# Chunks of 8 row pairs, 7 for two images, and the first convolution of the next chunk issued after the second of a chunk

### What is the reference?

```python
# x: [32, 64, 56, 56] float32
x = x + relu(bn2(conv3x3(relu(bn1(conv3x3(gn(x), w1))), w2)) + gn(x))   # gn: group norm, 32 groups
t = x.reshape(B, C, H * W).transpose(0, 2, 1)                           # tokens
t = t + sparse_attn(ln(t), k, v)          # in the kernel: one row vector per kv head, `att`
Wx = bn(einsum('bti,hi->bth', ln(t), W))  # batch statistics over all tokens
y = scan(lambda y, wx_t: sigmoid(wx_t + y @ V.T), over the 3136 tokens of each image)
return from_tokens(t + y)
```

### Which lines change?

A chunk has 8 row pairs (448 columns), and 7 chunks cover two images, so there are 112; the fourth of the seven takes the last four row pairs of one image and the first four of the next. Operations with a factor per image or per head are split there. The operands of two images stand in one array with a gap row between them. On TensorE the order in a turn becomes: V of k-2, second convolution of k, first convolution of k+1, D of k-1, U of k-2. The reciprocal is taken in place. Of the 16 slots of states, 5 instead of 7 stay out of the loop's buffers and are fetched back during it. The orders on ScalarE, GpSimd and VectorE stay the same but for the group norm's events.

```diff
-CPI = 4
-CP = PAIRS // CPI
+CPT = 7
+CP = 2 * PAIRS // CPT
-ODD_START = [0, CP + 1, 2 * CP + 1, 3 * CP + 1]
-ODD_COUNT = [CP + 1, CP, CP, CP]
+ODD_START = [0, 9, 17, 25, 34, 42, 50]
+ODD_COUNT = [9, 8, 8, 9, 8, 8, 8]
...
+UNITS_X = [(0, 8), (8, 16), (16, 24), (24, 28), (28, 32), (32, 40), (40, 48), (48, 56)]
+UNITS_AT = [(3,), (4, 5), (6,), (7,), (0,), (1,), (2,)]
-SLOTS_A = 7
+SLOTS_A = 5
...
         def odd_parts(c):
 
             a, b = ODD_START[c], ODD_START[c] + ODD_COUNT[c]
-            if c == 0:
-                return [(slice(C, P), 0, 1), (slice(0, P), 1, b)]
-            if c == CPI - 1:
-                return [(slice(0, P), a, b - 1), (slice(0, C), b - 1, b)]
-            return [(slice(0, P), a, b)]
+            cuts = sorted({a, b} | {r for edge in (0, PAIRS, PAIRS + 1, H_ROWS - 1) for r in (edge, edge + 1) if a < r < b})
+            parts = []
+            for lo, hi in zip(cuts, cuts[1:]):
+                top, bottom = lo in (0, PAIRS + 1), lo in (PAIRS, H_ROWS - 1)
+                parts.append((slice(C, P) if top else slice(0, C) if bottom else slice(0, P), lo, hi))
+            return parts
...
             def conv1(it, k):
-                g, c = it * SLOTS + k, k % CPI
-                image = it * UNROLL + k // CPI
-                pe.wait_ge(xn_l, image * CPI + min(c + 2, CPI))
+                g, c = it * SLOTS + k, k % CPT
+                pair = it * (UNROLL // 2) + k // CPT
+                first, count = ODD_START[c], ODD_COUNT[c]
+                pe.wait_ge(xn_l, pair * len(UNITS_X) + UNITS_NEEDED[c])
                 need(pe, h_h, g - 1)
...
             def turn(it, last):
                 for k in range(SLOTS + (DRAIN if last else 0)):
-                    g, c = it * SLOTS + k, k % CPI
-                    pair = gn_pair(it, k, last) if k < SLOTS else None
-                    if k + 1 < SLOTS or not last:
-                        conv1(it, k + 1)
-                    if pair and c == 1:
-                        group_mean(*pair)
+                    g = it * SLOTS + k
+                    event = gn_event(it, k, last) if k < SLOTS else None
+                    if event:
+                        group_mean(*event)
                     if began(it, k, V_LAG) and k - V_LAG < SLOTS:
                         pe.wait_ge(sq_l, g - 1)
                         need(pe, sd_done, g - 2)
...
                     if k < SLOTS:
                         pe.wait_ge(h_l, g + 1)
                         need(pe, s_done, g - 1)
-                        conv(ps2[k % 2], h_hi, h_lo, 1, c * CP, CP, 0).then_inc(c2_done, 1)
+                        conv2(k).then_inc(c2_done, 1)
+                    if k + 1 < SLOTS or not last:
+                        conv1(it, k + 1)
                     if began(it, k, T_LAG) and k - T_LAG < SLOTS:
                         pe.wait_ge(t_l, g)
                         need(pe, sq_h, g - 1)
...
-                        dve.reciprocal(rs_t[:, k % 2, :], sd_t[:, k % 2, :]).then_inc(rs_done, 1)
+                        dve.reciprocal(sd_t[:, k % 2, :], sd_t[:, k % 2, :]).then_inc(rs_done, 1)
```

### Where does the old version spend its time?

The page is one execution under the profiler, slowest core; times in us unless marked ns, Lnnn a source line. Parts: engine busy times, 40 slices in busy tenths (PEclk is TensorE's granted clock), DMA queues, the critical chain, the costliest instruction groups (busy, mean ns, idle before and its releaser), DMA issues.

```text
span 1244.4 us, 20116 instructions
## 1 busy us (share of the span) xinstructions
PE 1177.2 (95%) x6145; PEld 1112.0 (89%) x6145; DVE 1040.8 (84%) x1372; ACT 703.8 (57%) x1441; POOL 637.4 (51%) x562
## 2 busy tenths in 40 slices
PE   5999999999999999999999999999999997999870
PEld 4999999999999999999999999999999996665540
DVE  5688888888888888888888888888889888998768
ACT  3555666555666555665555555555656553776530
POOL 3455555454545455545454545455545451059991
PEclk9999999999999999999999999999999998999885
DMA  9243444444444444444545454545452327939997
GB/s 144 50 75 70 79 71 76 76 76 75 77 77 77 77 77 77 77 77 77 128 77 124 78 126 80 118 82 117 81 121 56 95 57 248 334 116 367 420 393 307
DMA packets 363183, 156.03 MB, mean 125 GB/s; under 512 B 351712, under 2 KB 352640, under 8 KB 361088
## 3 DMA queue, kind: packets, MB, share of 16 engines
q1 hardware_dynamic: 362016, 154.96, 51.7%
q10 hardware_dynamic: 1120, 0.50, 0.2%
HBM read 78.35 MB, written 77.07 MB: 125 GB/s over the span
## 4 chain that ended last, share of the span: by engine, by line
PE 86%; DVE 4%; POOL 4%; ACT 2%; DMA 2%; issue 1%; SPq 0%; DVEq 0%; ACTq 0%
PE bank L516 68%; PE bank L602 5%; PE bank L539 2%; PE bank L550 2%; PE bank L556 2%; PE bank L549 2%; PE bank L540 2%; PE bank L554 2%; PE bank L555 2%; POOL wxB L798 1%; POOL wxA L798 1%; DVE wxB L995 1%; DMA wxB<-wx_scratch 1%; ACT wxB L719 1%; POOL extra L798 1%
## 5 line engine op out<-in xcount | busy, mean ns | idle before, releaser
L516 PE MATMUL bank<-operands 128*128 128x392 f32 (+2 forms) x4608 | 891.9, 347 | 1.3 <-POOL operands L744 1.3
L516 PEld LDWEIGHTS bank<-operands 128*128 128x128 f32 x4608 | 842.7, 188 | 8.8 <-issue 1.9
L948 DVE RECIPROCAL extra<-extra 128x392 f32<-128x392 f32 x128 | 332.2, 2595 | 106.8 <-ACT extra L694 106.4
L759 POOL TENSOR_TENSOR operands<-extra,operands 128x392 fp32r<-128x392 f32 x128 | 138.8, 1084 | 305.2 <-ACT operands L677 305.2
L666 ACT ACTIVATE work<-bank,extra 64x56 f32<-64x56 f32 (+2 forms) x192 | 110.3, 574 | 164.1 <-PE bank L516 163.6
L759 POOL TENSOR_TENSOR operands<-work,operands 128x392 fp32r<-128x392 f32 x128 | 132.3, 1033 | 114.6 <-DVE operands L913 114.6
L677 ACT ACTIVATE extra<-bank 128x392 f32<-128x392 f32 x128 | 63.6, 497 | 207.6 <-PE bank L550 207.6
L751 POOL TENSOR_TENSOR operands<-work,operands 128x392 fp32r<-128x392 f32 (+1 forms) x128 | 126.6, 989 | 90.4 <-ACT operands L666 88.9
L929 DVE BATCH_NORM_STATS2 extra<-work 128x392 f32 (+1 forms) x128 | 117.2, 916 | 14.1 <-DVE work L922 11.1
L744 POOL TENSOR_TENSOR operands<-work,operands 128x392 fp32r<-128x392 f32 x128 | 120.6, 965 | 12.0 <-ACT operands L650 12.0
L908 DVE SCALAR_TENSOR_TENSOR work<-extra,work 128x392 f32<-128x392 f32 x128 | 106.6, 833 | 13.3 <-DVE extra L901 10.6
(11 more groups left out here) (103 smaller groups left out, 1162.6 us busy)
## 6 DMA issues: line engine op xcount, KB each, us to landing
work<-x SPq DMA_DIRECT2D x64, 392.0 KB, 6.3
t_scratch<-work SPq DMA_DIRECT2D x256, 98.0 KB, 2.4
wx_scratch<-work SPq DMA_DIRECT2D x64, 392.0 KB, 5.8
wxB<-wx_scratch SPq DMA_DIRECT2D x9, 1568.0 KB, 13.2
wxA<-wx_scratch SPq DMA_DIRECT2D x7, 1568.0 KB, 9.1
wxB<-t_scratch SPq DMA_DIRECT2D x14, 784.0 KB, 10.8
wxA<-t_scratch SPq DMA_DIRECT2D x14, 784.0 KB, 9.0
out<-wxB SPq DMA_DIRECT2D x14, 784.0 KB, 7.2
```

Source lines behind the costliest of these rows:

```text
L516: mm = pe.matmul(o[:, a - first:b - first, :], wk[:, n_conv, half, blk, dx, :], src[:, rows, dx:dx + W], start=(n == 0), stop=(n == last))
L759: pool.tensor_tensor(lo[:, n, :], whole[:, n, :], f32(hi[:, n, :]), ALU.subtract).then_inc(signal, 1)
L948: dve.reciprocal(rs_t[:, k % 2, :], sd_t[:, k % 2, :]).then_inc(rs_done, 1)
```

### How long did it take before?

| | |
|---|---|
| time, median of 3 runs | 1247.75 us (1246.55 to 1247.86) |
| the profiled execution | 1246.26 us, span 1244.4 us |
| TensorE busy (its weight loads) | 1177.2 us, 95% (1112.0 us) |
| VectorE, ScalarE, GpSimd busy | 1040.8, 703.8, 637.4 us |
| from 400 to 700 us: TensorE, VectorE, ScalarE, GpSimd busy | 300.00, 256.40, 174.75, 149.69 us |
| granted clock of TensorE from 40 to 1000 us, from 1080 us to the end | 1.00, 0.86 |
| ScalarE's evacuation, 64x56 and 128x392 | 0.39 and 0.68 us |

### What was expected?

The prediction took TensorE to bound the loop, with at most 1011 us of matmuls before and after. About 1248 us, plus 370 of waiting, plus 40 at image borders, less 7 saved, gave 1650 us, range 1580 to 1760.

### Did it help?

Slower: a run takes 48.4% more time than it did.

The changed kernel takes 1851.55 us (median of 4 runs, 1848.42 to 1852.24) where the kernel before, run beside it, takes 1247.74 us: a ratio of 1.4836, 95% interval 1.4813 to 1.486. The forecast was 1650 us, the range 1580 to 1760.

The account below looks back on a forecast made before the run.

Parts of the forecast that it names:

- The direction and the mechanism: TensorE in the loop: V waits in each chunk for the split squares; slower by over 0.2% given 0.96.
- The wait: TensorE ahead of V: 4.3 us from convolution to split squares, 1.0 covered, so 3.3 us per chunk, 370 us in all.
- the chunks at image borders: ScalarE's evacuation in up to four pieces, twice each: some 2.6 us more per image pair, 40 us in all.
- the clock: TensorE behind the gaps: if they drop its clock, as in parts of the tail, the run gets longer; no size given.
- The saving of 7 us: TensorE's matmul starts: one instruction stream in eight fewer may give back some 7 us.

### Why was the prediction wrong in its size?

**The direction and the mechanism held.** The prediction said that TensorE, which takes its instructions in order, would reach V (the variance, 2 matmuls) with only U (the projection, 3 matmuls) issued since D (the removal of the mean, 2 matmuls), before the squares that D feeds are there, because ScalarE first evacuates the convolution and takes a root. The trace after shows V waiting in every one of the 112 chunks, 381.5 us in all. The main cause of the 604 us is the new order on TensorE, which issues the next chunk's first convolution ahead of D and no longer between D and V: with the new chunks but the old order the kernel took 1254.12 us, and with the old chunks and the new order alone 1886.6 us, against 1248 us before.

**The wait was sized rightly, in part by luck.** It was forecast at 3.3 us a chunk plus 40 us for the chunks at image borders, which are evacuated in pieces: 3.3 + 40 / 112 = 3.66 us. Measured between 200 and 1000 us it is 3.85 us from U's last matmul to V, less the 0.20 us to the end of that matmul's issue: 3.65 us, 409 us over 112 chunks. (The 381.5 us above count from the end of the matmul itself, which is 0.37 us long.) Two small misses cancel in it: the shortest waits are 705.02 to 708.41 us less 0.20, 3.19 us and not 3.3, and what the other chunks add to that is some 52 us and not 40. In the chunk that lies in two images and is evacuated in four pieces, V comes 5.14 us after U's last matmul (774.95 to 780.09 us).

**The step that failed is the clock, which the prediction named and left out of the sum.** "If such gaps also drop TensorE's clock, as in parts of the tail, it gets longer" stood there without a price, and the range ended at 1760 us. The granted clock of the loop is 0.85 where it had been 1.00. From V to the next D the changed kernel needs 9.86 us for V and two convolutions, 38 matmuls. With the new chunks and the old order a whole chunk, without a wait, takes 9.12 us; less the five matmuls of D and U at 0.204 us that is 8.10 us for the same 38. So 1.76 us are lost in each chunk, 197 us in 112, and 1650 + 197 = 1847 us is within 5 us of the measured 1851.55 (1854 with the 7 us below that did not come). That this is the clock and not slow operands was shown by filling the gap of 98 of the 112 chunks with 15 idle matmuls each: V came no earlier, the clock stood at 0.98 to 1.00, V to D took 8.21 us, and the kernel 1732.61 us. The trace of the kernel before already had the price: in its last chunks, where the convolutions run out, the matmuls of U started 0.17 us apart, and 5 us later, behind two waits, 0.32 us apart, at a granted clock of 0.50 (in the last line, third from its end):

```profile
1036.09 0.34 PE L555 MATMUL bank<-operands 128*128 128x392 f32 x1
1036.26 0.34 PE L556 MATMUL bank<-operands 128*128 128x392 f32 x1
...
1041.20 0.53 PE L555 MATMUL bank<-operands 128*128 128x392 f32 x1
1041.52 0.53 PE L556 MATMUL bank<-operands 128*128 128x392 f32 x1
```

```profile
1040.00:1045.00 5.00, 3.86 (x10) 2.89 (x11) 4.93 (x5) 1.47 (x3) 1.01 (x1) 0.50 0.98 292
```

The Trainium skill, in "TensorE: Matmul & The Clock Gate", section "HAM oscillation — how this bites in real kernels", describes a loop whose waits, there for DMA, lower TensorE's clock again and again, so that each burst starts slow. This trace agrees that the price is paid in every pass, with a granted clock of 0.85 to 0.86 in every stretch of the loop; but the burst that starts at 708.41 us starts at the full clock, and the clock falls in the microsecond from 709 us.

**The saving of 7 us did not come.** The prediction expected one instruction stream in eight fewer to give back some 7 us. With the old order, seven large chunks take 63.84 us from D to D (9.23 + 8.98 + 8.97 + 9.45 + 9.24 + 9.22 + 8.75), and the eight small ones of before 63.54 (8.12 + 7.87 + 8.12 + 7.91 + 7.88 + 7.61 + 8.12 + 7.91): 0.3 us more for two images, 4.8 us in 16 pairs. In 200 us of the loop TensorE ran 957 matmuls of mostly 448 columns, 0.209 us each, and 1097 of mostly 392 before, 0.182 us: 1.146 times the time for 1.143 times the columns. The time went with the columns, and the gap row between two images adds columns: of the 4032 convolution matmuls 432 have 504 columns and 144 have 392, so a pair of images has 1008 columns more than before. At 2.4 GHz these are 0.42 us, an estimate, where 0.3 us more were measured. The rest of the 0.5% by which this kernel is slower lies in the start, 0.6 us, and behind the last convolution, 211.1 us against 209.0. The Trainium skill, in the same page's section "Wait — 56ns, not 53.3ns?", puts the fixed part of a matmul at about 2.5 ns above its columns; the 43 starts spared per pair would by that be worth 0.1 us, an estimate. The measurement has more than that fixed part, 0.204 us between two matmuls of D at 448 columns where columns alone at 2.4 GHz are 0.187 us, yet with 0.3 us more in place of 0.42 only some 0.1 us a pair was saved, 2 us in 16 pairs.

**What stays open.** How the wait divides between ScalarE's order and TensorE's was tried from one side only: with V moved behind the second convolution the kernel took 1582.08 us, since the second convolution then waits for the evacuation's split, 225.1 us in all. Putting the squares ahead of the evacuation on ScalarE wasn't tried.

### What carries over to other kernels?

When two stretches of work change places on an engine that runs in program order, count for each round trip through other engines what is left between its departure and its return; a swap that removes no instruction can expose the whole trip, here 3.65 us in 112 chunks. Where such a gap comes once a chunk on TensorE, look at the granted clock and price the gap twice: its length, and the slow matmuls behind it, here another 1.76 us, half as much again. The first proof is cheap: one kernel with the order alone, and one with idle matmuls in the gap.

### What did the runs show of the hardware?

The clock can fall inside a gap or only behind it. In the changed kernel's chunk at 705 us the gap ended at 708.41, and the granted clock read 1.00 up to 709, 0.65, 0.50, 0.50 and 0.65 in the next four microseconds, then 1.00 again. In one of its longest gaps, ended by V at 780.09, it stood at 0.70 on average from 776 to 780 us, with no matmul in these 4 us.

A shorter gap can leave the clock alone: with V behind the second convolution, the 1.63 us gap at 716 us was followed by 18 matmuls in 3.91 us, the 2.43 us gap at 703 us by 18 in 5.37 us, with a granted clock of 0.50 from 708 to 710. The length of the last gap alone doesn't decide: with the gap filled, a remaining gap of 1.66 us at 712 us was followed by a clock of 0.50 from 715 to 718.

More work made the changed kernel faster: 1470 matmuls whose result nobody reads, 310.7 us of busy time, shortened it by 119 us.
